# Products with values over all 128 keys of a tile at once, head by head and step by step

### What does this kernel compute?

```python
q, k, v = map(split_heads, (Q, K, V))              # 16 heads, 2048 tokens, 64 columns each
dots = jnp.einsum('bhik,bhjk->bhij', q, k) * scale
attn = jax.nn.softmax(dots, axis=-1)
out = jnp.einsum('bhij,bhjk->bhik', attn, v)       # the product the change acts on
out = out.transpose(0, 2, 1, 3).reshape(b, n, H * DH)
return out @ out_w.T + out_b
```

### What was edited?

One function, `pv`, takes the place of three. The products of a step are six matmuls of 128 rows, three for head 0 and then three for head 1, and each half of a round takes one step whole. The wait of the second half for the first (`pv_part`) and the wait for the round before are gone; the products of step g wait for `lo_ready` of step g alone.

```diff
--- before.py
+++ after.py
@@ -223,7 +223,7 @@
         aux_full, aux_free = sem("aux_full"), sem("aux_free")
         scores_ready = sem("scores_ready")
         probs_ready, hi_ready, lo_ready = sem("probs_ready"), sem("hi_ready"), sem("lo_ready")
-        pv_part, pv_done, half_done = sem("pv_part"), sem("pv_done"), sem("half_done")
+        pv_done, half_done = sem("pv_done"), sem("half_done")
         unit_part = sem("unit_part")
         numer_ready = [sem("numer0_ready"), sem("numer1_ready")]
         sums_in, recips_ready = sem("sums_in"), sem("recips_ready")
@@ -879,50 +879,24 @@
                         pe.wait_ge(rows_set, 3)
                 twin(ones, max_rows[g // T % 2], False, True)
 
-            def pv_half(g, swap):
-
-                p, jt = g // S % 2, g % T
-                passes = ((values_hi, probs_hi), (values_lo, probs_hi), (values_hi, probs_lo))
-                for j, (v, pr) in enumerate(passes):
-                    for r in range(2):
-                        e = r ^ swap
-                        ins = nc.tensor.matmul(ps[0:DH + 1, PV + e, :], v[p][half[r], e, jt, :],
-                                               pr[half[r], g % 4, e * CH:(e + 1) * CH],
-                                               start=not swap and jt == 0 and j == 0,
-                                               stop=bool(swap) and jt == T - 1 and j == 2)
-                        if j == 2:
-                            ins.then_inc(pv_done if swap else pv_part, 1)
-
-            def pv_first(q):
-
-                p, k = q // R, q // 8
-                if q % R == 0:
+            def pv(g):
+
+                p, jt, k = g // S, g % T, g // T
+                if g % S == 0:
                     pe.wait_ge(v_lo, 2 * p + 2)
                     pe.wait_ge(values_set, 4 if p == 0 else 8)
-                if q % 8 == 0 and k > 0:
+                if jt == 0 and k > 0:
                     for e in range(2):
                         pe.wait_ge(numer_ready[e], k)
-                if q > 0:
-                    pe.wait_ge(pv_done, 4 * q)
-                for g in (2 * q, 2 * q + 1):
-                    pe.wait_ge(lo_ready, g + 1)
-                    pv_half(g, 0)
-
-            def pv_second(q):
-                pe.wait_ge(pv_part, 4 * q + 4)
-                for g in (2 * q, 2 * q + 1):
-                    pv_half(g, 1)
-
-            def pv_whole(g):
-                p, jt = g // S % 2, g % T
                 pe.wait_ge(lo_ready, g + 1)
                 for e in range(2):
+                    out = ps[0:DH + 1, PV + e, :]
+                    v_parts = [v[p % 2][:, e, jt, :] for v in (values_hi, values_lo)]
                     hi, lo = (a[:, g % 4, e * CH:(e + 1) * CH] for a in (probs_hi, probs_lo))
-                    nc.tensor.matmul(ps[0:DH + 1, PV + e, :], values_hi[p][:, e, jt, :], hi, start=False, stop=False)
-                    nc.tensor.matmul(ps[0:DH + 1, PV + e, :], values_lo[p][:, e, jt, :], hi, start=False, stop=False)
-                    ins = nc.tensor.matmul(ps[0:DH + 1, PV + e, :], values_hi[p][:, e, jt, :], lo, start=False,
-                                           stop=jt == T - 1)
-                    if e == 0 and jt == T - 1:
+                    nc.tensor.matmul(out, v_parts[0], hi, start=jt == 0, stop=False)
+                    nc.tensor.matmul(out, v_parts[1], hi, start=False, stop=False)
+                    ins = nc.tensor.matmul(out, v_parts[0], lo, start=False, stop=jt == T - 1)
+                    if e == 0 and g == STEPS - 1:
                         ins.then_inc(half_done, 1)
                 ins.then_inc(pv_done, 2)
 
@@ -1070,7 +1044,7 @@
             for q in range(ROUNDS):
                 if 2 * q + 2 < STEPS:
                     in_halves = [u for u in plan.extra_at(q) if u in halves]
-                    for j, pv in enumerate((pv_first, pv_second)):
+                    for j in range(2):
                         if 2 * q + 3 + j < STEPS:
                             scores(2 * q + 3 + j)
                         if plan.max_at(q):
@@ -1078,7 +1052,7 @@
                         if j == 0:
                             for u in in_halves:
                                 unit_half(0, u)
-                        pv(q)
+                        pv(2 * q + j)
                         if j == 0:
                             for u in plan.extra_at(q):
                                 if u in halves:
@@ -1087,7 +1061,7 @@
                                     unit(*u)
                 else:
                     for g in (2 * q, 2 * q + 1):
-                        pv_whole(g)
+                        pv(g)
 
             pe.wait_ge(probs_ready, STEPS)
             pe.wait_ge(aux_free, 2 * len(plan.units))
```

### Where does the old version spend its time?

The page is one execution under the profiler, slowest core; times in us unless marked ns, Lnnn a source line. Parts: engine busy times, 40 slices in busy tenths (PEclk is TensorE's granted clock), DMA queues, the critical chain, the costliest instruction groups (busy, mean ns, idle before and its releaser), DMA issues.

```text
span 1469.5 us, 31668 instructions
## 1 busy us (share of the span) xinstructions
PE 1452.0 (99%) x12897; PEld 1171.6 (80%) x12897; DVE 1377.8 (94%) x1494; ACT 1161.8 (79%) x1199; POOL 207.2 (14%) x139
## 2 busy tenths in 40 slices
PE   8999999999999999999999999999999999999997
PEld 5687777878887887788988778778987788799764
DVE  8999999999999999999999999999999999999878
ACT  5888788877887878878888787887788877887884
POOL 6100320000100101001200012001110001100132
PEclk9999999999999999999999999999999999999999
DMA  1020222211122220122220222211222220132221
GB/s 49 1 8 3 16 8 9 11 7 12 7 8 11 9 14 5 7 11 9 16 9 4 8 9 16 9 9 5 14 9 9 10 8 4 7 61 10 9 8 30
DMA packets 19362, 17.30 MB, mean 12 GB/s; under 512 B 9937, under 2 KB 15569, under 8 KB 19217
## 3 DMA queue, kind: packets, MB, share of 16 engines
q1 hardware_dynamic: 19216, 15.28, 19.9%
HBM read 5.71 MB, written 1.05 MB: 5 GB/s over the span
## 4 chain that ended last, share of the span: by engine, by line
PE 95%; DVE 3%; issue 1%; ACT 0%; DMA 0%; POOL 0%; DVEq 0%; ACTq 0%
PE ps L889 48%; PE ps L848 32%; PE ps L932 8%; PE ps L1006 7%; DVE chunk_max L652 1%; DVE chunk_max L794 1%; DVE stats L605 0%; DVE xn L619 0%; PE ps L856 0%; DMA x_first<-in_x_dram 0%; DVE moments L609 0%; DVE xn L769 0%; DVE attn L721 0%; PE ps L1039 0%; DVE values_full L750 0%
## 5 line engine op out<-in xcount | busy, mean ns | idle before, releaser
L676 DVE TENSOR_TENSOR probs_lo<-probs,probs_hi 128x1024 fp32r<-128x1024 f32 x510 | 647.1, 1269 | 67.5 <-ACT probs_hi L471 59.7
L464 ACT ACTIVATE probs<-ps 128x1024 f32<-128x1024 f32 x512 | 525.7, 1027 | 231.3 <-PE ps L848 230.5
L652 DVE TENSOR_REDUCE chunk_max<-ps 128x2 f32<-128x1024 f32 x496 | 602.8, 1216 | 1.8 <-PE ps L932 1.8
L471 ACT CAST probs_hi<-probs 128x1024 fp32r<-128x1024 f32 x512 | 537.5, 1050 | 16.3
L848 PE MATMUL ps<-staged 64*128 64x512 f32 x3072 | 465.2, 396 | 1.1 <-ACT probs L464 1.1
L889 PE MATMUL ps<-probs_hi,values_hi 64*65 64x512 f32 x2040 | 441.3, 394 | 0.6 <-ACT numer L569 0.4
L889 PE MATMUL ps<-probs_lo,values_hi 64*65 64x512 f32 x2040 | 437.2, 390 | 0.0
L889 PE MATMUL ps<-probs_hi,values_lo 64*65 64x512 f32 x2040 | 436.5, 389 | 0.0
L848 PEld LDWEIGHTS ps<-staged 64*128 64x128 f32 x3072 | 317.0, 185 | 57.7 <-ACT probs L464 12.5
L889 PEld LDWEIGHTS ps<-probs_lo,values_hi 64*65 64x65 f32 x2040 | 173.6, 132 | 63.7
L932 PE MATMUL ps<-staged 64*128 64x512 f32 x1024 | 220.6, 393 | 2.0 <-DVE chunk_max L794 1.2
(11 more groups left out here) (118 smaller groups left out, 577.5 us busy)
## 6 DMA issues: line engine op xcount, KB each, us to landing
recip<-recip SPq DMA_DIRECT2D x31, 256.0 KB, 11.1
wp<-in_w_pair_dram SPq DMA_DIRECT2D x8, 257.0 KB, 2.7
x_first<-in_x_dram SPq DMA_DIRECT2D x4, 256.0 KB, 3.6
out_dram<-xn SPq DMA_DIRECT2D x4, 256.0 KB, 2.3
ffn<-in_w_ffn_dram SPq DMA_DIRECT2D x1, 832.0 KB, 14.2
wo<-in_w_out_dram SPq DMA_DIRECT2D x8, 64.0 KB, 1.8
max_rows<-minus_max SPq DMA_DIRECT2D x32, 4.0 KB
sums<-numer SPq DMA_DIRECT2D x31, 4.0 KB, 2.0
```

Of the source, the lines that this page charges most:

```text
L464: nc.scalar.activation(probs[:, g % 2, :].rearrange("p (b c) -> p b c", c=CH), ps[:, SC:SC + 2, :], ACT.Exp, scale=SCALE).then_inc(probs_r ...
L471: nc.scalar.copy(probs_hi[:, g % 4, :], probs[:, g % 2, :]).then_inc(hi_ready, 1)
L652: nc.vector.tensor_reduce(chunk_max[:, k % 2, :, t, c], ps[:, a:a + 2, :], AX.X, ALU.max).then_inc(aux_free, 2)
L676: nc.vector.tensor_tensor(probs_lo[:, g % 4, :], probs[:, g % 2, :], probs_hi[:, g % 4, :].bitcast(F32), ALU.subtract).then_inc(lo_ready, 1)
```

### How long did it take before?

| what | value |
|---|---|
| time, median of 2 runs | 1472.84 us |
| profiled execution, its own time | 1472.76 us |
| its span in the profile | 1469.5 us |
| TensorE matmuls (PE), busy | 1452.0 us, 99% |
| TensorE weight loads (PEld), busy | 1171.6 us, 80% |
| VectorE (DVE), busy | 1377.8 us, 94% |
| ScalarE (ACT), busy | 1161.8 us, 79% |
| share of TensorE in the chain that ended last | 95% |
| of it, products with values (L889) and scores (L848) | 48% and 32% of the span |
| granted TensorE clock, mean | 0.999 of full speed |

### What did the forecast say?

TensorE was taken to bound the kernel; 0.16 us into the whole array plus 0.14 us back, 0.30 us in about 510 steps, gave 153 us: 1473 + 153 = 1626 us. Predicted 1620 us, range 1530 to 1680 us.

### Faster or slower?

Run time went up by 11.6%.

The kernel takes 1642.35 us (two runs, 1641.93 and 1642.76) against 1472.84 us before: 1.116 times, 95% interval 1.114 to 1.118. The change makes it 169.5 us slower. The profiled execution took 1641.93 us; its span is 1640.0 us.

A forecast was written before the change was run, and what follows sets the result against it.

The forecast's parts named there:

- TensorE sets the end where the change acts: TensorE, with 95% of the chain of waits, was said to bound the kernel, a 64-row pair starting every 0.22 to 0.23 us.
- the products themselves cost the same: Products with values: six pairs of 64 rows become six matmuls of 128 rows, also starting 0.23 us apart.
- the waits taken away are worth 0: Removed waits, for the first half and the round before: said to hold nothing back in the steady part, counted 0.
- two changes of rows in a step are the cost: Changes between 64-row pairs and the whole array, twice a step: 0.30 us in each of about 510 steps, 153 us.
- The change into 128 rows: First 128-row matmul 0.33 us after the pair ahead, second 0.29 us later, against 0.23 each: 0.16 us lost.
- The change back: Pairs start 0.20 us after a 128-row matmul of 128 columns, itself 0.06 us of work: 0.14 us lost.
- The strongest way to the other side: Losses beside the changes were semaphore waits and weights load behind running matmuls: 1473 us, within 2%; that outcome's chance 0.15.
- within 2%: Outcome for the whole kernel: time within 2% of the 1473 us before; chance 0.15.

### Why was the prediction right, and which of its terms was off?

The kernel became 169.5 us slower (1642.35 against 1472.84 us) because TensorE, which sets the end, now changes between pairs of 64-row matmuls and 128-row matmuls twice in each of 509 of its 512 steps, and each pair of changes costs it about 0.34 us (0.335 by the mean step, 2.885 us against 2.550, and 0.346 by the medians). The rest of the change is worth nothing, to within a few us.

- **That TensorE sets the end where the change acts: right.** It holds 95% of the chain before and 96% after. VectorE, 94% busy before, does the same work at 85%.
- **That the products themselves cost the same: right.** Six pairs of 64 rows took six slots of 0.23 us, and six matmuls of 128 rows take six slots of 0.23 us. With the scores and maximum products issued over 128 rows as well, so that a step holds no change of rows, the kernel took 1475.8 us against 1471.6 us for the one before on the same chip, with the new products and their waits left as they are. (It no longer keeps the heads' scores and maxima apart, but has as many slots, and it still changes rows for 31 small transposes, which is worth some 7 us.)
- **That the waits taken away are worth 0: right, to within a few us.** That same run has none of them and gains nothing, and in the kernel before the pairs behind these waits start 0.23 us after the pair ahead, like all others.
- **That two changes of rows in a step are the cost: right.** With the maximum product moved between the two heads, so that there are four changes in a step, the kernel took 1815.3 us (one run), another 173 us.
- **The change into 128 rows, forecast at 0.16 us: about right.** It costs 0.15: the first product starts 0.326 us after the pair ahead and the second 0.283 us after it, where a slot is 0.231.
- **The change back, forecast at 0.14 us: too small.** It costs 0.20: the first pair starts 0.326 us after the last product, and the second 0.335 us after the first. The estimate counted the first pair's delay alone, and took it from one place of the trace before where the pairs start 0.20 us after a 128-row matmul of 128 columns, put at 0.06 us of work. Neither part holds. With the scores and maximum products issued over 128 rows, so that no change follows, the next matmul starts 0.125 us after that same one, so 0.06 was too little. And that place could not show the second pair's delay: the pair there waited for VectorE, as its load tells.

```profile
32.55 0.19 PEld L932 LDWEIGHTS ps<-staged 64*128 64x128 f32 x2 [0.32 <-DVE minus_max L667]
```

So 0.14 stood where the first pair's delay is 0.095, and nothing where the second's is 0.104. The two errors offset each other in part; that the term came within 0.06 us was luck. With it the sum was 0.30 us a step, 153 us, where the mean step grew by 0.335 and the kernel by 169.5.

- **The strongest way to the other side, that the losses beside these changes were waits on semaphores: wrong.** With the maximum product between the heads, the first product of head 1 waits on no semaphore and starts late all the same: 0.43 us after the pair ahead, of which a slot and that pair's own uncovered load make 0.335. The 15% given to "within 2%" rested on that.

Each change has two parts. One does not depend on the load: the first load in the other form starts about 0.095 us later than the pace, in both directions (0.326 us after the last start, where a slot is 0.231), and whether it has 65 or 128 columns. The other is the weight load that now hides behind no matmul, 0.8 ns a column: 0.05 us for 65 columns going in, 0.10 us for 128 coming back. With the first load after the change back cut from 128 columns to 65 the kernel took 1615.0 us, 27 us less; with the first load after the change in grown from 65 to 128 it took 1668.7 us, 26 us more. By the medians 0.190 us of a step are fixed and 0.156 us are load; over 509 steps that is 97 and 79 us, 176 together, against 171 by the mean step and 169.5 measured.

The Trainium skill ("TensorEngine Tiling (Array Packing)", section "Key Properties") says that changing the tiling mode, unlike changing the tile, drains TensorE. The fixed 0.095 us each way agrees with it. The emptying of the array was not tried by itself, so that it is what fills these 0.095 us stays an inference; that they belong to the change of rows is shown. The Trainium skill ("TensorE: Matmul & The Clock Gate", section "LDWEIGHTS") puts a load at its columns divided by 1.2 in ns, however many rows it has; by that, as an estimate, 107 ns for 128 columns and 54 for 65, and the exposed 0.104 and 0.052 us agree.

### What carries over to other kernels?

Where 64-row matmuls run side by side (here because a head has 64 columns), a 128-row product of 512 columns in the same stream costs no more by itself, but every passage between the two cost 0.095 us here plus the first weight load, about 0.8 ns a column (at the granted clock of 0.999); count the passages per step, and either keep the whole stream in one form or gather many slots between two passages. If a passage must be, let the narrowest weight load come first. To find such a loss, look at the distances between starts and at loads that begin together with their own matmul: busy shares and waits do not show it, PE read 99% in every one of these kernels, from 1472 to 1815 us.

### What did the runs show of the hardware that was not expected?

In the kernel whose steps are all 128-row matmuls the loads hide as well as in pairs of 64 rows: its profile gives a mean of 135 ns for a load of 65 columns, and the matmuls start 0.23 us apart. So it is the change of form, and not the use of all rows, that exposes a load.

Nor is a change of rows the only thing that exposes one. At one place of the kernel before, where the second half of a round has no other matmuls between it and the first half that it waits for, a 64-row pair starts 0.49 us after the pair ahead, and the next 0.28 us behind it, as after a change of rows, though the rows are the same:

```profile
1433.71 0.40 PE L889 MATMUL ps<-probs_lo,values_hi 64*65 64x512 f32 x2
1434.20 0.45 PE L889 MATMUL ps<-probs_hi,values_hi 64*65 64x512 f32 x2
1434.48 0.39 PE L889 MATMUL ps<-probs_hi,values_lo 64*65 64x512 f32 x2
```

So one late start with an exposed load behind it, as in the last round of the kernel before, does not tell a change of rows from a wait; the kernel with four changes in a step does, where a product that waits on nothing starts late.

The cost of the change into 128 rows did not depend on what ran before. Behind 64-row pairs of only 128 columns the second 128-row product starts 0.491 us after the last pair (median of 45 places), and 0.345 us in the kernel whose steps are all 128-row matmuls, where nothing changes. The difference is 0.146 us, against 0.147 us behind pairs of 512 columns.
